# A new order of work for the five engines of a two-layer mixture, state-space and attention kernel

## The edit

`PLAN` is replaced: the slots of all steps are new. Steps, instructions, buffers and waits of each step stay. Beside it, the bank counters are handed out in TensorE's order instead of in the order of each step's earliest slot, and the numbers of the `cb` steps in a loop ahead. Parts of the plan:

```diff
     # ln_a dve, ln_p pool, ln_b dve act, ln_c pe act dve, m_in pe act, m_conv dve x4, ...
-    "mamba0": (124, 130, 133, 136, 138, 141, 143, 145, 148, 151, 155, 157, 160, 172, 183, 175, 180, 186, 191,
-        193, 203, 209, 204, 222),
+    "mamba0": (113, 119, 122, 123, 128, 129, 131, 133, 137, 138, 143, 145, 147, 150, 157, 154,
+        156, 159, 162, 171, 172, 187, 190, 202),
     # the last slot of states0 was 374 and is 368, that of states1 was 538 and is 539
-    "states0": (212, 194, 211, 215, 214, 195, ...
+    "states0": (192, 164, 191, 197, 194, 166, ...
     # sp (first twelve), act, dve or pool, for chunks 0 to 15
-    "split": (22, 10, 19, 35, 17, 31, 37, 26, 34, 60, 47, 55, 71, 64, 67, 86, 77, 82, 95, 84, 88, 117, 103,
-        114, 149, 142, 146, 178, 144, 173, 201, 174, 185, 254, 184, 205, 210, 217, 216, 225,
-        242, 268, 292, 294),
+    "split": (20, 13, 18, 23, 19, 21, 39, 31, 35, 49, 43, 47, 168, 67, 72, 184, 70, 76, 209, 78,
+        82, 262, 116, 140, 314, 221, 233, 332, 234, 292, 363, 251, 305, 418, 269, 360, 344, 381,
+        371, 388, 383, 475, 584, 590),
     # "pairs": the last pair of call 0 (uh pe act, ug pe, ac dve, cb pool, down pe, ye act, yt pe dve),
     # and the first three pairs of call 1
-        ... 97, 101, 105, 108, 111, 115, 118, 120, 123, 107, 119, 127,
-        131, 135, 147, 113, 122, 129, 134, 139, 153, 116, 125, 137, 164, 167, 188, ...
+        ... 85, 95, 93, 98, 102, 107, 109, 110, 112, 111, 115,
+        118, 124, 126, 151, 114, 127, 121, 132, 135, 155, 130, 134, 161, 165, 170, 181, ...
     # the end of call 1 (ye act, yt pe dve)
-        ... 227, 230, 238,
+        ... 207, 211, 213,
-    "late_warm": (689, 690, 691, 692, 693, 698, 699),
+    "late_warm": (355, 678, 684, 689, 694, 697, 699),
...
-    steps.sort(key=lambda s: min(s.at.values()))
+    steps.sort(key=lambda s: s.at.get("pe", min(s.at.values())))
...
+    for s in sorted((s for s in steps if s.kind == "cb"), key=lambda s: min(s.at.values())):
+        s.by_pool = weighs_on_pool(s.b)
+        cbs[s.by_pool] += 1
+        scaled[s.b] = s.by_pool, cbs[s.by_pool]
     for s in steps:
...
-        if kind == "cb":
-            s.by_pool = weighs_on_pool(s.b)
-            cbs[s.by_pool] += 1
-            scaled[s.b] = s.by_pool, cbs[s.by_pool]
```

More of the change, by code:

```diff
@@ L66 @@
 PLAN = {
[29 rows of a table removed]
-    "split": (22, 10, 19, 35, 17, 31, 37, 26, 34, 60, 47, 55, 71, 64, 67, 86, 77, 82, 95, 84, 88, 117, 103,
-        114, 149, 142, 146, 178, 144, 173, 201, 174, 185, 254, 184, 205, 210, 217, 216, 225,
-        242, 268, 292, 294),
-    "setup": (170, 500, 506, 508, 515, 518),
-    "warm": (0, 1, 2, 4, 7, 9, 13, 14, 16, 18, 20, 33, 39, 49, 63, 121, 140, 182, 206, 207),
-    "spread": (56, 59, 62, 66, 70, 73, 79, 81, 91, 94, 96, 98, 109, 112, 126, 128, 152, 154, 156, 159, 161,
[6 rows of a table removed]
-    "pairs": (23, 41, 27, 48, 61, 74, 40, 45, 52, 58, 68, 87, 46, 54, 57, 69, 76, 92, 65, 75, 72, 78, 85, 100,
[21 rows of a table removed]
-    "late_warm": (689, 690, 691, 692, 693, 698, 699),
[29 rows of a table added]
+        "split": (20, 13, 18, 23, 19, 21, 39, 31, 35, 49, 43, 47, 168, 67, 72, 184, 70, 76, 209, 78,
+        82, 262, 116, 140, 314, 221, 233, 332, 234, 292, 363, 251, 305, 418, 269, 360, 344, 381,
+        371, 388, 383, 475, 584, 590),
+        "setup": (100, 466, 471, 472, 507, 520),
+        "warm": (0, 1, 2, 4, 7, 9, 11, 12, 14, 16, 26, 30, 32, 50, 125, 189, 195, 199, 203, 206),
+        "late_warm": (355, 678, 684, 689, 694, 697, 699),
+        "spread": (57, 58, 62, 65, 71, 75, 81, 84, 88, 91, 96, 99, 106, 108, 117, 120, 139, 142,
[6 rows of a table added]
+        "pairs": (24, 27, 41, 55, 61, 73, 37, 46, 59, 64, 68, 90, 44, 56, 63, 69, 79, 97, 53, 60,
[20 rows of a table added]
 }
```

## The computation

```python
x = x + 0.5 * _L0_ffn_ref(_layernorm(x), ...)   # 8 experts, hidden 192, the best 2 of each token
x = x + _L0_attn_ref(_layernorm(x), ...)        # mamba: 256 channels, 16 states, a scan over time
x = x + 0.5 * _L0_ffn_ref(_layernorm(x), ...)
x = x + 0.5 * _L1_ffn_ref(_layernorm(x), ...)   # 8 experts and a shared one, hidden 256
x = x + _L1_attn_ref(_layernorm(x), ...)        # Fourier binding: DFT, products, cumulative sum, inverse
x = x + 0.5 * _L1_ffn_ref(_layernorm(x), ...)

# an expert layer
comb = softmax(top_k(x @ Wr, 2)) as a row of 8 weights
y = (silu(x @ W1) * (x @ W3)) @ W2 ;  out = sum over experts of y * comb
# the scan, for each of 16 states
h = h * exp(dt * A) + dt * B * u ;  y = sum over states of h * C
```

## Baseline

| what | value |
|---|---|
| time, median of 3 runs | 279.46 us |
| profiled execution, slowest core (core 7) | 280.9 us |
| other cores of that execution | 273.8 to 275.8 us |
| busy over the span: TensorE, VectorE, ScalarE, GpSimd | 242.8, 179.4, 159.7, 138.0 us |
| TensorE busy in 0 to 50, 50 to 150, 150 to 281 us | 47.9, 71.6, 123.3 us |
| VectorE busy in 50 to 150 us | 81.8 us |
| longest wait of TensorE, for `y_t` of ScalarE at a `yt` | 8.4 us |
| shares of the chain that ended last | TensorE 53%, VectorE 15%, ScalarE 12%, issue 10% |

### Its profile

One profiled execution on the slowest core, in us unless ns is written; L12 is line 12 of the kernel. 1 busy time (PEld: TensorE's weight loads), 2 busy tenths in 40 slices (PEclk: granted clock), 3 DMA queues, 4 the chain that ended last, 5 costly groups with the idle time before them and its releaser, 6 DMA issues.

```text
span 280.9 us, 4654 instructions; the slowest of 8 cores (273.8 to 280.9 us)
## 1 busy us (share of the span) xinstructions
PE 242.8 (86%) x1463; PEld 195.6 (70%) x1463; DVE 179.4 (64%) x474; ACT 159.7 (57%) x324; POOL 138.0 (49%) x124
## 2 busy tenths in 40 slices
PE   8899999916609954989989999999899999999995
PEld 6788887803305422855746999988788898879994
DVE  1476349267998789779996627354497454875331
ACT  3467466996669852686844644461934467434450
POOL 2008564879733695119740264563317606470562
PEclk9979999986985699599999999999999999999999
DMA  3964811272533242123000000000000000000001
GB/s 67 304 141 138 236 47 37 63 265 86 144 85 113 93 122 85 46 75 122 29 1 2 0 2 0 0 2 1 2 0 1 2 0 4 1 0 2 0 4 37
DMA packets 9513, 16.58 MB, mean 59 GB/s; under 512 B 1288, under 2 KB 2832, under 8 KB 9360
## 3 DMA queue, kind: packets, MB, share of 16 engines
q1 hardware_dynamic: 9488, 16.27, 19.4%
HBM read 15.94 MB, written 0.33 MB: 58 GB/s over the span
## 4 chain that ended last, share of the span: by engine, by line
PE 53%; DVE 15%; ACT 12%; issue 10%; POOL 4%; DMA 4%; SPq 1%; DVEq 0%; ACTq 0%; POOLq 0%
PE y L767 14%; PE flow L681 9%; PE flow L682 8%; PE flow L683 8%; DVE decay L1163 6%; PE misc L741 3%; DMA x<-x_dram 3%; PE m_c L816 3%; ACT decay L990 2%; DVE scan L1170 2%; POOL val L1250 2%; ACT xn L883 1%; PE m_c L697 1%; PE misc L798 1%; DMA bc_sb<-bc_dram 1%
## 5 line engine op out<-in xcount | busy, mean ns | idle before, releaser
L1250 POOL TENSOR_TENSOR val<-val,spread_w 128x512 f32<-128x512 f32 x56 | 71.7, 1290 | 78.3 <-ACT spread_w L905 51.0
L681 PE MATMUL flow<-xt_hi,w_hi 128*128 128x256 f32 x240 | 77.1, 321 | 0.7 <-ACT val L913 0.5
L682 PE MATMUL flow<-xt_lo,w_hi 128*128 128x256 f32 x240 | 68.4, 285 | 0.0
L683 PE MATMUL flow<-xt_hi,w_lo 128*128 128x256 f32 x240 | 68.2, 284 | 0.0
L767 PE MATMUL y<-val,w_down 128*128 128x256 f32 x240 | 61.0, 383 | 0.8 <-POOL val L1250 0.6
L1099 DVE TENSOR_TENSOR val<-val,flow 128x512 f32<-128x512 f32 x56 | 38.0, 685 | 31.7 <-PE flow L683 20.6
L681 PEld LDWEIGHTS flow<-xt_hi,w_hi 128*128 128x128 f32 x240 | 46.3, 193 | 5.0 <-DVE xt_lo L1040 1.4
L767 PEld LDWEIGHTS y<-val,w_down 128*128 128x128 f32 x240 | 42.0, 190 | 8.2 <-POOL val L1250 2.2
L913 ACT ACTIVATE val<-flow 128x512 f32<-128x512 f32 x60 | 34.9, 597 | 21.6 <-PE flow L683 14.0
L682 PEld LDWEIGHTS flow<-xt_lo,w_hi 128*128 128x128 f32 x240 | 46.4, 193 | 0.6 <-issue 0.2
L1259 POOL TENSOR_TENSOR scan<-dtu,bc_sb 128x512 f32<-128x512 f32 x32 | 40.0, 1270 | 13.4 <-PE m_c L816 9.7
(11 more groups left out here) (152 smaller groups left out, 306.6 us busy)
## 6 DMA issues: line engine op xcount, KB each, us to landing
bc_sb<-bc_dram SPq DMA_DIRECT2D x32, 256.0 KB, 3.2
stage<-split_dram SPq DMA_DIRECT2D x15, 256.0 KB, 4.6
w_down<-down_dram SPq DMA_DIRECT2D x1, 1152.0 KB, 7.8
w_down<-down_dram SPq DMA_DIRECT2D x1, 768.0 KB, 9.3
sel<-sel_dram SPq DMA_DIRECT2D x1, 288.0 KB, 8.4
stage<-split_dram SPq DMA_DIRECT2D x1, 264.0 KB, 5.6
proj<-proj_dram SPq DMA_DIRECT2D x1, 257.5 KB, 3.8
x<-x_dram SPq DMA_DIRECT2D x2, 128.0 KB, 5.1
```

The source lines that it names most:

```text
L681: nc.tensor.matmul(out, w[0], xs[0], start=True, stop=False)
L682: nc.tensor.matmul(out, w[0], xs[1], start=False, stop=False)
L683: return nc.tensor.matmul(out, w[1], xs[0], start=False, stop=True)
L1250: tt(v, v, spread_of(s), ALU.mult).then_inc(cb_pool, 1)
```

## On the chip

The edit cost 3.3% of the run time.

The new order made the kernel slower. It takes 288.77 us (median of 4 runs, 288.25 to 290.11) against 279.62 us for the kernel before on the same chip (median of 4, 279.21 to 280.45): 1.033 times the old time, 95% interval 1.030 to 1.036. The forecast was 276.5 us. In the profiled executions the median core went from 275.2 to 285.3 us, and all eight cores took part (273.8 to 280.9 us before, 283.4 to 286.5 us after).

A forecast was written before the change was run, and what follows sets the result against it. The prediction took the two scans to bind between 50 and 150 us, with VectorE busy for 81.8 of 100 us, and TensorE to bind the tail. It summed 279.5 - 1.5 - 1.5 to 276.5 us, range 272.8 to 280.3 us.

The forecast's parts named there:

- Up to 50 us and from 150 us on no order can win much: Both ends of the kernel: TensorE counted busy for 47.9 of 50 us and 123.3 of 131 us, so little to win.
- The three `uh` groups move behind the `yt`: TensorE, call 1: three groups, 3.9 us, no longer precede the `yt` completing span 0 at 35.33 us; 1.5 us counted.
- The splits of chunks 8 to 15 leave the start of the scan: GpSimd and ScalarE, 50 to 70 us: eight splits costing 10.2 and 4.8 us move later; 1.5 us counted.
- Every microsecond by which a scan ends earlier moves the end: Call 3 needs span 0's whole scan, so ending it earlier removes TensorE idle time and moves the end, microsecond for microsecond.
- The work is the same: Whole kernel: unchanged work and a tail still bound by TensorE, so only the two gains of 1.5 us count.
- The rival: TensorE's idle time before `yt` isn't won back; late splits delay GpSimd's drives or call 3's weights: 281.5 us, slower chance 0.16.

## Review

### Why the prediction was wrong

The forecast was 276.5 us; measured are 288.77 us, 9.2 us above the kernel before.

**The main cause of the slowdown** is that the new order puts small VectorE operations beside GpSimd's long ones. Such operations, with operands that all lie in SBUF, stood still until the GpSimd operation was over: 21 of them on the median core with 16.9 us too much in all, against 8 with 5.2 us before. Where VectorE binds, or where TensorE waits in order behind such a chain, the end pays for it. With GpSimd's products thinned to one column from call 3 on, the new order ran 5.8 us faster and the old one only 1.6 us; with one line of VectorE, the bias, read from PSUM, the new order gained 2.3 us. Those are about 4.2 and 2.3 us of the 9.2 us. They weren't tried together, so their sum is argued and not measured. Some 1.6 us of the 4.2 us are the clock: behind a stall that these waits brought or lengthened, the granted clock of TensorE fell to 0.50 for 3.4 us once on each core, and with the products thinned it didn't on any.

**Up to 50 us and from 150 us on no order can win much.** The busy times behind it were 1.1 us off each (46.8 of 50 us and 124.4 of 131 us are right), which changes little. It may be true for a gain, but the forecast took it as if none could be lost there, and this was its first mistake. In the last part the old order had nearly every step ready in time on TensorE. The new one has three steps that come too early, with idle time of 2.7, 1.7 and 1.1 us, and behind one of the first two a clock at half for 3.4 us. The last part lost 6.4 us (from 3.7 us behind at 96 us of work to 10.1 us at the end). With four TensorE slots changed the kernel took 285.13 us and no clock fell behind 150 us.

**The three `uh` groups move behind the `yt`, worth 1.5 us.** The step itself came, the size somewhat too large: the sum of span 0 starts 1.0 us earlier (32.3 against 33.3 us, median of the cores). But the way from it to the scan failed: GpSimd starts the first drive at 55.8 us in both, so nothing of it reached the scan. The new order has four products of call 1 just ahead of that drive (5.43 us without a pause on GpSimd); that they are the reason is argued, no run took them away. A group was also priced at 1.3 us by a row with half the clock; at full clock its matmuls take 0.12 us each, 0.7 us.

**The splits of chunks 8 to 15 leave the start of the scan, worth 1.5 us.** This step failed. The slots of the splits did go to later ranks, but six of GpSimd's eight stayed between 40 and 112 us. The forecast also read a scan at 65.60 us as the first; on that core the first ran at 59.22 us, ahead of the split at 59.94 us that was to hold it up. What moved was the loads of the splits: they stand behind a store that waits 30 us, meet the loads of the scan, and the first scan ended 1.7 us later (two kernels with the same code up to there differ by 1.2 us) instead of 3 us earlier. With the loads issued early the kernel gained 1.4 us.

**Every microsecond by which a scan ends earlier moves the end.** This held, against the forecast, where it was tried: the second scan became 4.0 us longer, 2.3 us of it by the bias operations alone, and with these mended the kernel gained 2.3 us. For the whole change it held in part: of the 5.7 us lost in the two scans 3.7 us were left at 96 us of work.

**The work is the same.** The instructions are, but their times aren't: VectorE was busy 7.9 us longer with the same 474 instructions. The forecast put this at nothing without a reason, and the main cause lies in it.

**The rival** of the forecast, slower by late splits at 281.5 us, had the direction but neither the cause nor the size.

**What stays open:** some 1.7 us of the longer second scan are without a test; VectorE has four `stats` operations in it in the new order against two, from a norm that moved in. In the first scan VectorE's waits beside GpSimd are 2.8 us against 0.4 us before (medians of the cores), and no run took them away, so they may be a part of its later end beside the loads. The step at 212 us (2.6 us) lost 1.9 us even with the TensorE slots changed, and 1.5 us with thin products against the old order with the same edit, so it has more than the one cause. That the order was laid out without these waits is argued from the result; no run shows how it was made.

### What to carry to other kernels

A static order for engines that work in order needs more than durations and hand-over times: a small operation of VectorE that took 0.17 us in one trace took up to 1.3 us beside a GpSimd operation of 1.28 us, and a tight order has no slack for it. Before such an order is trusted, look in the new trace for two things: groups whose busy time grew with the same count of instructions, and waits of the bound engine that the old list doesn't have. Then look at the granted clock behind these waits, on every core, since one core alone can mislead. Small mends can do much: an operand read from PSUM, four TensorE slots and earlier loads took 7.3 us off the median core.

### What the runs showed of the hardware

A wait for the shared access to SBUF appears as busy time of VectorE and in no list of waits: `pair_w`, on two elements a partition, took 0.87 us in the new kernel and 0.16 us in the same order with GpSimd's products thinned, with the same instructions ahead of it.

After the idle time at 212 us the granted clock fell on core 0, though TensorE was at work again (windows of the new kernel, core 0; the last three columns are granted clock, DMA share and GB/s):

```profile
213.00:214.00 1.00, 0.22 (x2) 0.25 (x3) 0.96 (x6) 0.00 (x0) 0.59 (x1) 1.00 0.00 0
214.00:215.00 1.00, 1.00 (x8) 1.00 (x7) 0.16 (x1) 0.47 (x2) 0.39 (x1) 0.60 0.00 0
215.00:216.00 1.00, 1.00 (x7) 1.00 (x6) 0.69 (x1) 0.52 (x1) 0.89 (x1) 0.50 0.03 8
216.00:217.00 1.00, 1.00 (x5) 0.81 (x5) 0.51 (x1) 0.34 (x1) 0.00 (x0) 0.50 0.00 0
217.00:218.00 1.00, 1.00 (x6) 0.74 (x5) 0.18 (x1) 0.04 (x1) 0.82 (x1) 0.70 0.00 0
218.00:219.00 1.00, 1.00 (x12) 0.99 (x10) 0.00 (x0) 0.49 (x2) 0.74 (x2) 1.00 0.00 0
```

It stood at 0.50, the level of 1.2 GHz, for two windows and was back at 1.00 at 218 us; five to seven matmuls fall into one of these microseconds, against twelve in the last. On this core the longer idle time at 172 us wasn't followed by such a fall (1.00 in every window up to 180 us). On cores 1, 2, 3 and 6 it was the other way round: a fall behind the 2.7 us at 172 us and none behind the 1.7 us at 212 us, in the same program with the same idle times. With thin products the idle time at 212 us was 1.4 us, and no core's clock fell behind it. So a stall of TensorE can cost more than its length: in the new kernel one fall on each core, worth about 1.6 us. Why it follows the one stall on four cores and the other on the rest, no run shows.
